# Decoder layer with a routed expert stage: tiles in pairs, row scatters paced by VectorE events

### What is the reference?

```
x = _layernorm(x + _L0_attn_ref(x, ...))      # gated linear recurrence, two heads of 64
x = _layernorm(x + _L0_xattn_ref(x, ctx, ...)) # 16 heads of 8; keys and values of the ctx row
                                               # that each token scores highest
x = _layernorm(x + _L0_ffn_ref(x, ...))        # 16 experts, 4 per token:
    probs = softmax(x @ router_w + router_b); topw, topi = top_k(probs, 4)
    for each expert: out += (gelu(x @ w1e + b1e) @ w2e + b2e) * combine_weight
```

### What does the change do?

- **Scatters of stage 2 are paced.** While there is still a `keys` to come, the second DMA of `scatter(b)` waits for `maxima(b+7, 0)`, the third for `normal(b+3)` (`x2_ready`) and the fourth for `maxima(b+7, 3)`. This holds for b = 0 to 24; the last seven batches are as before.
- **Stage 3 works on pairs of tiles.** NT is 143, in 72 pairs, the last with one tile. PE does two transposes, then four matmul calls of `hidden`, then four of `outputs`, with one signal for each of the three; the order is `turn_in(m+4)`, `hidden(m+2)`, `outputs(m)` for pair m. ACT copies a pair in one instruction of 256 columns, DVE adds the bias of a pair in one, and POOL issues two scatters behind one wait. There are two buffers each of `xinT`, `hid` and the three kinds of PSUM bank, four of `wcur` and `yout`, eight of `xin`, each for a pair. SP waits for the scatters of the pair eight before.
- **Before stage 4** PE does two 512-column matmuls into an unused bank after each of the last four pairs' scatters has landed, and four more after that.
- **Stage 4**: pair f = 1 is weighed by ACT, in eight instructions; `shift3` is two `tensor_scalar` in place of one `scalar_tensor_tensor`.

```diff
-        NT = N_TOK * TOP // P + NE
-        UNROLL = 12
+        NT = N_TOK * TOP // P + NE - 1
+        PAIR = 2
+        XR, WR = 8, 4
+        LEAD_X, LEAD_W = 4, 2
...
-        BY_POOL = [f for f in range(NF) if f % 4 != 0]
+        BY_DVE, BY_ACT = [f for f in range(NF) if f % 4 == 0], [1]
...
-        xinT = [expert_part(f"xinT{p}", [P, P]) for p in range(4)]
-        hid = [expert_part(f"hid{p}", [P, NI, P]) for p in range(3)]
+        xinT = [expert_part(f"xinT{p}", [P, PAIR * P]) for p in range(2)]
+        hid = [expert_part(f"hid{p}", [P, PAIR, NI, P]) for p in range(2)]
...
                 for r in range(TOP):
+                    if paced and r == 1:
+                        pool.wait_ge(s("mx_ready"), NQ * (b + 7) + 1)
+                        pause(pool)
+                    if paced and r == 2:
+                        pool.wait_ge(s("x2_ready"), b + 4)
+                        pause(pool)
+                    if paced and r == 3:
+                        pool.wait_ge(s("mx_ready"), NQ * (b + 7) + NQ)
+                        pause(pool)
                     pool.indirect_dma_start(words, ...)
...
-                    scatter(i, c - 6)
+                    scatter(i, c - 6, there(i, c + 1))
...
+            def results_to_rows(i, d):
+                m = XR * i + d
+                pool.wait_ge(s("y_ready"), m + 1)
+                pause(pool)
+                for j in range(tiles_of(m)):
+                    pool.indirect_dma_start(ys, ...)
...
+            def outputs(i, d):
+                m = XR * i + d
+                pe.wait_ge(s("hid_ready"), m + 1)
+                if not (isinstance(m, int) and m < 2):
+                    pe.wait_ge(s("y_ready"), m - 1)
+                for j in range(tiles_of(m)):
+                    for c in range(NI):
+                        mm = pe.matmul(psY3[d % 2][:, j * E:(j + 1) * E], ...)
+                mm.then_inc(s("result_ps"), 1)
...
+            def keep_busy():
+                pe.matmul(banks[7][:, :], ident[:, :], X[:, 0:4, :]..., start=True, stop=True)
...
+            for m in range(NP - WR, NP):
+                pe.wait_ge(s(f"y_out{m % WR}"), sent(m))
+                keep_busy()
+                keep_busy()
+            for n in range(4):
+                keep_busy()
...
+            def weigh(f):
+                act.wait_ge(s(f"y_in{f % YB}"), 16 * (f // YB) + 16)
+                for c in range(FB):
+                    for j in range(TOP):
+                        y = yin[f % YB][:, c, j * E:(j + 1) * E]
+                        ins = act.activation(y, y, ACT.Copy, scale=gates[:, FB * f + c, j:j + 1])
+                ins.then_inc(s("weighed_by_act"), 1)
...
-                dve.scalar_tensor_tensor(nm3[f % 4][:, :], mv3[f % 4][:, :, 0], -1.0, rs3[f % 4][:, :], ALU.mult, ALU.mult).then_inc(s("nm3_ready"), 1)
+                for c in range(FB):
+                    ins = dve.tensor_scalar(nm3[f % 4][:, c:c + 1], mv3[f % 4][:, c, 0:1], rs3[f % 4][:, c:c + 1], -1.0, ALU.mult, ALU.mult)
+                ins.then_inc(s("nm3_ready"), 1)
```

More of the change, by code:

```diff
@@ L253, in there, with tiles_of, sent @@
             return not isinstance(i, int) or 0 <= c < B
+        def tiles_of(m):
+            return NT - PAIR * (NP - 1) if isinstance(m, int) and m == NP - 1 else PAIR
+        def sent(m):
+            return 16 * sum(tiles_of(k) for k in range(m % WR, m + 1, WR))
         def weigh_rows(eng, f):
@@ L386, in _ @@
[L386 to L396 removed]
+                row = [regs.enter_context(sp.register(f"row{j}")) for j in range(PAIR)]
@@ new lines, in hidden @@
+            def hidden(i, d):
+                m = XR * i + d
+                pe.wait_ge(s("xinT_ready"), m + 1)
+                pe.wait_ge(s("w_ready"), m + 1)
+                if not (isinstance(m, int) and m < 2):
+                    pe.wait_ge(s("hid_ready"), m - 1)
+                for j in range(tiles_of(m)):
+                    for c in range(NI):
+                        mm = pe.matmul(psH[d % 2][:, (j * NI + c) * P:(j * NI + c + 1) * P], wcur[d % WR][:, j, c * P:(c + 1) * P], xinT[d % 2][:, j * P:(j + 1) * P], start=True, stop=True)
+                mm.then_inc(s("hid_ps"), 1)
@@ new lines, in round_of @@
+            def round_of(i, first=0):
+                for d in range(first, XR):
+                    if not isinstance(i, int) or XR * i + d + LEAD_X < NP:
+                        turn_in(i, d + LEAD_X)
+                    if not isinstance(i, int) or XR * i + d + LEAD_W < NP:
+                        hidden(i, d + LEAD_W)
+                    outputs(i, d)
+            turn_in(0, 0)
+            turn_in(0, 1)
+            hidden(0, 0)
+            turn_in(0, 2)
+            hidden(0, 1)
+            outputs(0, 0)
@@ new lines, in hidden @@
+            def hidden(i, d):
+                m = XR * i + d
+                act.wait_ge(s("hid_ps"), m + 1)
+                if not (isinstance(m, int) and m < 2):
+                    act.wait_ge(s("result_ps"), m - 1)
+                for j in range(tiles_of(m)):
+                    for c in range(NI):
+                        ins = act.activation(hid[d % 2][:, j, c, :], psH[d % 2][:, (j * NI + c) * P:(j * NI + c + 1) * P], ACT.Gelu,
+                                             bias=wcur[d % WR][:, j, 2 * I + c:2 * I + c + 1])
+                ins.then_inc(s("hid_ready"), 1)
```

235 lines of the change are left out of this document (122 added, 113 removed).

### What did one profiled run look like?

How to read it: one execution, slowest core, us unless ns; L and a number is a source line. 1 busy time by engine, 2 the same in 40 slices (tenths; PEclk the granted TensorE clock), 3 DMA queues, 4 the chain that set the end, 5 groups by cost and what they waited for, 6 DMA issues and landing times.

```text
span 790.6 us, 17513 instructions
## 1 busy us (share of the span) xinstructions
PE 592.9 (75%) x4222; PEld 474.8 (60%) x4222; DVE 455.4 (58%) x1551; ACT 392.4 (50%) x1124; POOL 400.4 (51%) x496
## 2 busy tenths in 40 slices
PE   5787887897988888888887605776788676767395
PEld 2465566575766666666665405766777575657374
DVE  4788997586565555454665485444444443444276
ACT  4577894575444444444454304444444444444226
POOL 3767552014544444444555573555555555565392
PEclk9988999699575556655766556898888989998799
DMA  5000101122222122212116542222222222222392
GB/s 174 15 28 15 36 2 30 37 54 63 62 62 58 54 56 57 61 52 61 50 54 166 178 122 72 69 71 68 76 78 74 72 70 70 65 73 68 107 376 81
DMA packets 88395, 60.01 MB, mean 76 GB/s; under 512 B 39292, under 2 KB 78850, under 8 KB 88096
## 3 DMA queue, kind: packets, MB, share of 16 engines
q1 hardware_dynamic: 78496, 42.12, 19.5%
q0 software_dynamic: 8704, 16.87, 6.5%
q10 hardware_dynamic: 1152, 0.53, 0.2%
HBM read 33.10 MB, written 23.21 MB: 71 GB/s over the span
## 4 chain that ended last, share of the span: by engine, by line
PE 47%; issue 9%; another core or an unknown queue 7%; DVE 7%; ACT 3%; POOL 3%; DMA 2%; POOLq 1%; ACTq 0%; DVEq 0%; SPq 0%
PE bank L937 12%; PE bank L944 10%; PE bank L929 6%; PE bank L747 5%; PE bank L721 3%; POOL xs L566 3%; PE bank L738 2%; DVE mx L1415 2%; PE bank L965 2%; PE bank L713 1%; PE bank L850 1%; PE bank L729 1%; ACT hid L1213 1%; ACT xinT L1206 1%
## 5 line engine op out<-in xcount | busy, mean ns | idle before, releaser
L592 POOL DMA_INDIRECT ys<-yout,xin x144 | 142.9, 992 | 122.0 <-DVE yout L1670 77.1
L937 PE MATMUL bank<-xinT,wcur 128*128 128x128 f32 x584 | 111.2, 321 | 66.8 <-ACT xinT L1206 61.1
L566 POOL DMA_INDIRECT xs<-xrow,slots x128 | 128.3, 1003 | 41.7 <-issue 41.7
L937 PEld LDWEIGHTS bank<-xinT,wcur 128*128 128x128 f32 x584 | 91.2, 223 | 81.2 <-ACT xinT L1206 61.1
L1213 ACT ACTIVATE hid<-bank,wcur 128x128 f32<-128x128 f32 x292 | 91.3, 365 | 81.5 <-PE bank L937 62.5
L1415 DVE TENSOR_REDUCE mx<-bank 128x4 f16<-128x308 f32 x128 | 61.2, 478 | 111.7 <-remote 63.4
L1670 DVE TENSOR_TENSOR yout<-bank,wcur 128x128 f32<-128x128 f32 x144 | 41.8, 290 | 124.8 <-PE bank L944 98.3
L944 PE MATMUL bank<-wcur,hid 128*128 128x128 f32 x576 | 100.1, 302 | 0.0
L556 POOL TENSOR_TENSOR bd<-src,bmask 101x308 f16<-101x308 f16 x32 | 22.3, 697 | 153.4 <-DVE w L1422 120.5
L1111 ACT ACTIVATE Ex<-bank 77x512 f32<-77x512 f32 x128 | 72.8, 589 | 38.4 <-remote 29.9
L944 PEld LDWEIGHTS bank<-wcur,hid 128*128 128x128 f32 x576 | 88.8, 221 | 0.0
(11 more groups left out here) (214 smaller groups left out, 1257.5 us busy)
## 6 DMA issues: line engine op xcount, KB each, us to landing
xin<-xs SPq DMA_DIRECT2D x156, 64.5 KB
yin<-ys SPq DMA_DIRECT2D x16, 512.0 KB
qs<-qtrip SPq DMA_DIRECT2D x96, 32.0 KB
ys<-yout,xin POOLq DMA_INDIRECT x144
xTg<-xT_dram SPq DMA_DIRECT2D x8, 256.0 KB, 3.0
X<-x_dram SPq DMA_DIRECT2D x1, 2048.0 KB, 9.8
x1s<-X SPq DMA_DIRECT2D x32, 64.0 KB, 1.8
qtrip<-qhl SPq DMA_DIRECT2D x32, 64.0 KB
```

Of the source, the lines that this page charges most:

```text
L566: pool.indirect_dma_start(words, bass.IndirectOffsetOnAxis(ap=slots[p][:, r:r + 1], axis=0), xrow[p][:, r, 0:RW], None).then_inc(s(f"scatt ...
L592: pool.indirect_dma_start(ys, bass.IndirectOffsetOnAxis(ap=xin[p][:, :].bitcast(U32)[:, E:RW], axis=0), yout[p][:, :], None, bounds_check= ...
L937: mm = pe.matmul(psH[p % 3][:, c * P:(c + 1) * P], wcur[p % QUAD][:, c * P:(c + 1) * P], xinT[p % 4][:, :], start=True, stop=True)
```

### How fast was the old version?

| | |
|---|---|
| runs | 793.50, 793.53, 794.67 us; median 793.53 |
| the profiled execution | 792.32 us, of which 790.6 us span |
| busy over the span | PE 592.9, DVE 455.4, ACT 392.4, POOL 400.4 us |
| mean granted TensorE clock | 0.785 of full speed |
| stage 2, 130 to 440 us | PE busy 262.3, POOL busy 131.1 us |
| costliest POOL groups | 144 scatters to `ys` 142.9 us, 128 scatters to `xs` 128.3 us |

### Did it help?

The kernel now needs 6.9% less time.

The changed kernel takes 739.9 us in the median of four runs (738.5 to 743.0), beside 794.1 us of the kernel before on the same chip: a ratio of 0.931, with a 95% interval of 0.926 to 0.936. The forecast was 723 us, in a range from 670 to 778. The sign and the range held; 54 us were gained where 70.5 were forecast. The profiled execution took 740.4 us with a span of 738.6 us, against 792.3 and 790.6 us before.

The account below looks back on a forecast made before the run. No engine was busy enough to be the bound; closely spaced scatters were taken to hold back PE's signals, idling PE and lowering its clock. 793.5 - 47 (pacing) - 20 (pairs) - 3.5 (stage 4) = 723 us, range 670 to 778.

Parts of the forecast that it names:

- a hold: Stages 2 and 3: closely following scatters hold back PE's signals until the last scatter is about 1.95 us old.
- Rival C: Stage 2: pacing brings little, holds move or come from something else such as SP's query DMAs; 764 us, chance 0.20.
- rival E: Slower: each scatter in flight holds PE's signals, however far apart; 818 us, chance 0.08.
- Pacing: Stage 2: event waits between scatters cut a step from 10.15 to 8.2 us, 47 us less over 24 steps.
- the longer filling of the pipeline: Start of the expert stage: a pair must be through each engine before the next begins; 1 us added.
- Pairs: Expert stage: working on two tiles takes 1.63 us a tile instead of 1.74; 21 us less.
- The forecast cycle: POOL in the expert stage: two pairs back to back, release, bias addition and 0.26 hand-over; 6.5 us for four tiles.
- a hold of 2.4 us then costs PE some 0.5 us: Expert stage: with pairs, a PE step depends on the ACT step before it, 1.7 us of work in PE's 2.4.
- B: Rival: nothing is held any more, 1.3 us a tile in the expert stage; 643 us, chance 0.11.
- D: Rival: pairs bring nothing, 1.74 us a tile, while pacing works; 743 us, chance 0.12.
- The last stage: Stage 4: faster shift frees DVE, PE comes next at 1.72 us a sum; gain 3.5 us, between 0 and 6.
- the extra matmuls: Ahead of stage 4: full clock saves up to 2 us on the first sums, late ending costs up to 1.5; net 0.

Follow-up runs that it names:

- plain_rows: Changed kernel without pacing, POOL's stage 2 scatters replaced by plain DMAs of the same rows to consecutive rows; one execution of 667.3 us.
- wider_spacing: Changed kernel with stage 2's event waits replaced by POOL fills of 512 columns between a step's scatters; 712.4 us, ratio 0.895 to the kernel before.
- results_spaced: Changed kernel with a POOL fill of 384 columns ahead of every result scatter of the expert stage; 744.0 us, ratio 0.934 to the kernel before.
- best_spaced: Changed kernel with 512-column fills in stage 2, 12 input buffers, 8 output buffers and 256-column fills ahead of result scatters; 703.5 us, ratio 0.895.
- pacing_alone: Kernel before with only the three event waits of pacing put into its stage 2 scatters; 748.4 us, ratio 0.951 to the kernel before.
- ring_of_12: Changed kernel with 12 input buffers for pairs in the expert stage, not 8; 731.1 us, ratio 0.925 to the kernel before.
- the seven: Pairs: kernels with the changed kernel's result stage, median 235.8 us. Last stage: kernels with four output buffers and the new shift, median 47.2 us.
- no_pacing: Changed kernel with the four scatters of a stage 2 step issued one behind the other again; 770.3 us, ratio 0.976 to the kernel before.

### Why was the prediction right, and where it was off?

**The cause, right.** The prediction said it would be wrong above all if a hold had another cause than the density of scatters. The releases behind scatters at different distances, the same GpSimd work with distance put in (24 us less), and plain DMAs in the same places of the program say it is the density of scatters. Rival C falls with plain_rows, where SyncE's query DMAs stay, and rival E with wider_spacing and results_spaced, where a scatter starts every 1.6 to 2.0 us for most of the time and 1 release of 96 and none of 416 are late. The class in between, from 1.4 to 1.6 us, is where the bound was too sharp: the forecast took 1.6 as harmless, which held, and had no price for 1.5. Nor is the last distance all: in best_spaced every other scatter of the result stage comes 1.48 us behind the one before, the next 1.81 behind it, and 2 releases of 416 are late.

**Pacing, 42 us instead of 47.** The step came out at 8.41 us, not 8.1 to 8.2, and the working was right in its sum but not in its places: that the sum came so near is luck, since one hold was forecast where there is none, and one came where none was forecast. The clock is 0.82, where near 0.9 was forecast. The second scatter was forecast 1.3 us behind the first, as the close pair that holds `maxima` 1. It came 1.7 to 1.85 us behind in most steps and held nothing. The third was forecast 3.0 behind the second. It came 1.5 behind in about every other step (2.2 in the others), since `x2_ready` comes early, and that close pair held the last maxima, until 1.77 us after its start. The fourth had to wait for them and came 2.8 to 3.1 behind the third. The `keys` behind it on POOL then kept PE waiting, as forecast (1.99 us from the fourth scatter to the next first one; 23.9 us in the page's row). Pacing by events gives whatever distances the events have.

**Behind the last step, 5 us not forecast.** The forecast had 1 us for the longer filling of the pipeline. From the first load to the first result scatter it is 8.5 us before, but 10.1 in pacing_alone, which works in single tiles too, and 10.2 to 11.7 in the kernels with pairs. The issue of the last scatters took 50.8 us before and 53.9 in after, and 47.7 to 53.3 in the others (without plain_rows). By the sums (62.2 and 62.6 against 63.3 to 67.2) the pairs cost 1 to 5 us here. Which wait it is that costs them stays open; no kernel was made for it.

**Pairs, 14 to 18 us instead of 21 (20 with the filling).** A tile takes 1.69 us in the profile of after, and 1.65 to 1.68 in its fellows; 1.63 was forecast. The forecast cycle was four scatters in 6.5 us. Measured are bursts of mostly four or six, with 3.2 us in the median from the start of a burst's last scatter to the next one, where 2.6 were forecast. Its POOL rows answer to the earlier trace rows, the DVE row to the earlier trace rows:

```profile
548.30 0.98 POOL L617 DMA_INDIRECT ys<-yout,xin  x1 [0.30 <-DVE yout L1765]
549.59 0.98 POOL L617 DMA_INDIRECT ys<-yout,xin  x1 [0.31 <-issue]
...
553.45 0.98 POOL L617 DMA_INDIRECT ys<-yout,xin  x1 [0.30 <-issue]
557.00 1.05 POOL L617 DMA_INDIRECT ys<-yout,xin  x1 [2.57 <-DVE yout L1765]
```

```profile
555.72 0.43 DVE L1765 TENSOR_TENSOR yout<-bank,wcur 128x256 f32<-128x256 f32 x1 [3.03 <-remote]
```

DVE's bias addition was released at 555.72, 2.27 us after the start of the last scatter, and 1.28 more passed until the next one. Over the 23 bursts the release comes 1.93 us after the last scatter (the forecast had 1.95), the addition takes 0.42 (0.42), and from its end to the next scatter it is 0.85 us, where the sum had 0.26. These three make the measured 3.2. So the term that was mis-sized is the hand-over from DVE to POOL. It is no new cost: in before it is 0.85 too, and the earlier trace rows show it, 614.28 - (613.13 + 0.29) = 0.86. At 23 bursts its 0.59 us are 14 us; that most bursts are longer than the forecast's four gave part of them back.

The other step that failed is "a hold of 2.4 us then costs PE some 0.5 us". It counted only PE's waits for ACT, and PE stands 74.5 us ahead of its transposes, 67.7 of them for loads. A load waits for scatters to land, and SyncE can issue it late on top (the last section shows such a stretch). Making the loads early (ring_of_12) brought 2.4 us, because they were one of several late events. Rivals B and D are both out: 1.3 and 1.74 us a tile were their figures. (B's sum takes 55 us for the pairs where the bound that it names is 70; with 70 it would be about 628 us. That changes neither the range nor a chance.)

**The last stage, 1.6 us instead of 3.5 by these two profiles, 2.6 by the median of the seven.** `shift3` takes 0.32 us for its two instructions beside POOL's multiplications, as forecast, but with four buffers that is not where the time comes from: with the old form the stretch is 46.6 us. What is left in the difference is the pair on ScalarE, which I didn't try alone, and nothing from the extra matmuls. The sums were forecast 1.72 apart without a break; a 3.70 us wait for a store stands in between. The forecast had asked what comes next only among the engines, not among the buffers: with eight of them the stretch is 43.2.

**What the size hung on.** By the medians 16 us were missing. The spans of the two profiles differ by 51.9 us, 18.6 less than the 70.5 forecast: 5 are in the steps, 4 behind them, 7 in the pairs (3 by the median of the seven kernels), 2 in the last stage and 1 ahead of the steps. No rival had happened; each term was somewhat too large. For the pairs the mis-sized hand-over is enough; for the others my reading is that each assumed that one wait goes and the next late one is the only one behind it.

### What carries over to other kernels?

When a signal is late by about two microseconds and the profile can't name its releaser, list the other engines' DMA issues by start time and count late hand-overs by their distance: here such a table set the cause apart (26 of 50 against none of 80). If dense indirect DMAs are the cause and the engine that issues them has time to spare, put a fixed distance between them with filler work of the issuing engine, and not with waits for events, whose times move once the holds are gone (7.42 us a step against 8.41). Where that engine is the bound itself, as in the expert stage, the filler gives nothing. And when a wait is removed, look for the next one among the buffers of the ring too, not among the engines alone.

### What did the hardware show that I had not expected?

In the result stage the instructions of SyncE's sequencer stretch. In the chain of waits of after, a stretch with dense scatters (start, duration, what):

```profile
550.77 0.43 issue
551.23 0.72 SPq L394
551.94 0.70 issue
552.66 0.71 issue
553.37 0.70 SPq L394
554.10 0.70 issue
554.81 0.69 issue
555.57 0.33 SPq L394
555.90 0.05 issue
```

The same instructions take 0.04 or 0.33 us outside. The view of the line's instructions gives minimum, median and maximum in ns: after first, then results_spaced, with distance between the scatters.

```profile
L394 SPq FUSED_REGOPS  x123: 2/44/727, 462.5 to 670.3; - x123
```

```profile
L394 SPq FUSED_REGOPS  x125: 3/44/218, 460.0 to 674.1; - x125
```

Counting every register instruction of the result stage, 12 to 33 of some 330 of SyncE's take over 0.25 us in the twelve kernels with dense result scatters, and 1 and 2 in results_spaced and best_spaced. It is SyncE's sequencer alone: no register instruction of PE, ACT, DVE or POOL takes over 0.09 us, in either stage of any kernel. And it is not the hold of stage 2 in another form, as one could think. There the order is the other way round: with dense scatters, and 26 late maxima, none of SyncE's 129 is long (before, no_pacing), and in wider_spacing, with one late, 8 are, up to 0.68 us. What stretches them stays open.

The Trainium skill, in SBUF — State Buffer, Who interferes with whom, says that PE and ACT never wait on anyone and that a DMA doesn't contend with a compute engine. That is said of the ports of SBUF. A late release here is 0.7 to 3.1 us long in stage 2 and goes when the scatters are spaced or plain, so dense scatters do cost TensorE time in this trace; whether a port has a part in it no run shows.

A scatter of stage 3 costs POOL 0.98 to 1.00 us when DVE copies nothing into `wcur` meanwhile and up to 1.31 beside a copy (17 of 143 over 1.2 us in after), a plain DMA of stage 2 0.57 us. POOL's fills of 384 columns take 0.45 us alone and 0.69 beside a copy (results_spaced), and the copy itself 0.79 instead of 0.50: both are stretched. The same page of the Trainium skill, in its box The "DVE blocks DMA" trap, has such a copy lock GpSimd out of the shared port pair while it runs; the section behind it (A bandwidth-pool intuition that's wrong) puts a DMA at 620 ns alone and 3100 ns beside a copy. The trace agrees that the two engines hinder each other. The scatters lose 0.33 us at most, none of the 2.5 us that these two figures would add and that the prediction set against its sum; but the copies here are 0.50 us long, so a lock that ends with the copy could not add 2.5 us. Whether the longer fills and copies wait for each other or share, their durations don't tell.
